# Attention blocks ordered half batch by half batch, with rows in four slots and four tiles routed behind the last block

### Which function is being tuned?

```python
# x: (4, 1024, 128), 16 heads of 8; 8 experts of width 512, the top 2 of each token
scores = einsum('bhqd,bhkd->bhqk', q, k) / sqrt(8)        # q, k, v = split_heads(x @ w.T * s + b)
ctx = einsum('bhqk,bhkd->bhqd', softmax(scores), v)
x1 = layernorm(x + ctx @ w_o.T * s_o + b_o)
pr, idx = top_k(x1 @ Wr + br, 2); w = softmax(pr)         # routing
y = sum over the two experts e of w_e * ((silu(x1 @ W1[e] + b1[e]) * (x1 @ W2[e] + b2[e])) @ W3[e] + b3[e])
out = layernorm(x1 + y)
```

### Which lines change?

Blocks of a stage are now the four head groups of one half batch, so that every block has its own slot of rows: one query half (one transfer) and the group's keys (three). There are four slots; two of the key slots lie in the memory that half of the context buffer took, since the context now needs only two halves of a batch. `LAG` is 1: the tiles of a stage's half are routed in the next stage, and four are left at the end, in one round. GpSimd copies a group's values for every block instead of every second. The load of `x_all` moves from the SyncE queue to the ScalarE queue. The stages' loop bodies become 0, 1, (2, 3, 4), (5, 6) and 7.

```diff
-LAG = 2
+LAG = 1
+ROW_SLOTS = 4
...
         probs = sb("probs", [P, 2, GH, HALF])
-        ctx_all = sb("ctx_all", [P, 2, GROUPS, S])
+        spare = sb("spare", [P, 4 * GROUPS * HALF])[:, :]
+        ctx_all = spare[:, 0:2 * GROUPS * HALF].rearrange("p (a g t) -> p a g t", a=2, g=GROUPS)
+        k_more = spare[:, 2 * GROUPS * HALF:4 * GROUPS * HALF].bitcast(BF16).rearrange("p (n h t) -> p n h t", n=2, h=GH)
+        q_rows = [q_mem[n // 2][0:KROWS, n % 2, :] for n in range(ROW_SLOTS)]
+        k_rows = [k_mem[n][0:KROWS, :, :] for n in range(2)] + [k_more[0:KROWS, n, :, :] for n in range(2)]
...
-        PART_STEPS, PARTS_DMAS, ROWS_DMAS = 4, 2 * PARTS, 2 + PARTS
+        PART_STEPS, PARTS_DMAS, ROWS_DMAS = 4, 2 * PARTS, 1 + PARTS
...
         LAST = 4 * (MACROS - LAG)
-        last_banks = [[score[n // 2][:, n % 2, :] for n in range(4)], [block_ps[0], block_ps[1], acc, misc]]
-        rounds = [[(LAST + 4 * n + rr, rr, last_banks[n][rr]) for rr in range(4)] for n in range(2)]
-        last_rows = [xrow, xrow_last]
+        last_tiles = [(LAST + rr, rr, score[rr // 2][:, rr % 2, :]) for rr in range(4)]
...
-                    (1, LAG, True, False, False, False), (LAG, LAG + 1, True, True, True, False),
+                    (LAG, LAG + 1, True, True, True, False),
                     (LAG + 1, MACROS - LEAD, True, True, False, False),
                     (MACROS - LEAD, MACROS - 1, False, True, False, False), (MACROS - 1, MACROS, False, True, False, True)):
...
-            def load_rows(grp, slot, stored):
-
-                sp.wait_ge(s["parts_out"], stored * PARTS_DMAS * 16)
-                b, g = grp // GROUPS, grp % GROUPS
-                heads = bass.ds(g * GH, GH)
-
-                for half in range(2):
-                    sp.dma_start(q_rows[slot][0:ROWS, half, :],
-                                 q_dram[bass.ds(b, 1), :, :, half, heads, :].rearrange("b i d h q -> (b i d) (h q)").unsqueeze(1)
-                                 .to_broadcast([PARTS * D, PARTS, GH * HALF])).then_inc(rows_ready[slot], 16)
+            def load_rows(m, uu, stored):
+
+                hold(sp, s["parts_out"], stored * PARTS_DMAS * 16, s["sp_passed"])
+                b, half, heads = m // 2, m % 2, slice(uu * GH, (uu + 1) * GH)
+                sp.dma_start(q_rows[uu][0:ROWS, :],
+                             q_dram[bass.ds(b, 1), :, :, bass.ds(half, 1), heads, :].rearrange("b i d n h q -> (b i d n) (h q)").unsqueeze(1)
+                             .to_broadcast([PARTS * D, PARTS, GH * HALF])).then_inc(rows_ready[uu], 16)
                 for i in range(PARTS):
-                    sp.dma_start(k_rows[slot][i * PARTS * D:(i + 1) * PARTS * D, :, :].rearrange("r h t -> r (h t)"),
+                    sp.dma_start(k_rows[uu][i * PARTS * D:(i + 1) * PARTS * D, :, :].rearrange("r h t -> r (h t)"),
                                  k_dram[bass.ds(b, 1), :, :, heads, :].rearrange("b d j h t -> (b d j) (h t)")
-                                 ).then_inc(rows_ready[slot], 16)
...
             sp.wait_ge(s["consts_k"], 2)
-            load_rows(0, 0, 2)
-            load_rows(1, 1, 2)
-            sp.dma_start(x_all[:, :, :], x.rearrange("(t p) h -> p t h", p=P)).then_inc(s["ld_x"], 16)
+            for uu in range(2):
+                load_rows(0, uu, 2)
             store_parts(2, parts_first[2])
-            load_max(0, 0, 0)
+            sp.wait_ge(s["dump_sent"], 16)
+            sp.wait_ge(s["parts_out"], LEAD * PARTS_DMAS * 16)
+            for uu in range(2, 4):
+                sp.dma_start(k_rows[uu][ROWS:KROWS, :, :], k_rows[0][ROWS:KROWS, :, :]).then_inc(rows_ready[uu], 16)
+                load_rows(0, uu, 2)
+            load_max(0, 0)
             sp.dma_start(w1[:, :, :], W1.rearrange("e d f -> d e f")).then_inc(s["ld_ffn"], 16)
             sp.dma_start(wb[:, :, 0:DFF], W2.rearrange("e d f -> d e f")).then_inc(s["ld_ffn"], 16)
...
-                load_max(4 * m + 1, 0, 1)
-                load_max(4 * m + 2, 1, 0)
-                if rows:
-
-                    sp.wait_ge(score_ready[1], (4 * m + 2) * KT)
-                    load_rows(2 * m + 2, 0, m + LEAD if proj else 2 * B)
-                load_max(4 * m + 3, 1, 1)
-                if proj:
-                    if more:
-                        load_xT(m + LEAD + 1)
-                    store_parts(m + LEAD)
-                if rows:
-                    load_max(4 * m + 4, 0, 0)
-                    sp.wait_ge(score_ready[1], (4 * m + 4) * KT)
-                    load_rows(2 * m + 3, 1, m + LEAD if proj else 2 * B)
+                for uu in range(4):
+                    if uu == 3 and proj:
+                        if more:
+                            load_xT(m + LEAD + 1)
+                        store_parts(m + LEAD)
+                    if rows or uu < 3:
+                        load_max(4 * m + uu + 1, (uu + 1) % 4)
+                    if rows:
+                        hold(sp, score_ready[1], (4 * m + uu + 1) * KT, s["sp_passed"])
+                        load_rows(m + 1, uu, m + LEAD if proj else 2 * B)
...
             max_T(0)
+            pe.wait_ge(rows_ready[1], ROWS_DMAS * 16)
             for i in range(MAX_BLOCKS // 2):
-                max_block(1, 0, 1, i)
...
-                        if kt == KT // 2 and half == 0 and not (last and uu == 2):
-                            pe.wait_ge(rows_ready[1 - slot], (m + 1 + slot) * ROWS_DMAS * 16)
+                        if kt == KT // 2 and not (last and uu >= 2):
+                            at, more = (uu + 2) % 4, (uu + 2) // 4
+                            pe.wait_ge(rows_ready[at], ((m + more + 1) * ROWS_DMAS + (1 if at > 1 else 0)) * 16)
                         max_blocks(block_plan[kt][:1])
                         if kt == 0:
                             pe.wait_ge(s["max_rows"], (u + 1) * 16)
-                        scores(u, kt, 0, slot, half)
+                        scores(u, kt, 0, slot)
...
                             epi_ranks(e - 1, (uu - 1) % 4, misc, e)
                         max_blocks(block_plan[kt][2:3])
-                        if kt == 1 and half == 0:
-                            pe.wait_ge(v_ready[slot], m + 1)
+                        if kt == 1:
+                            pe.wait_ge(v_ready[uu % 2], 2 * m + uu // 2 + 1)
                         if kt > 0:
-                            weigh(u, kt - 1, slot)
+                            weigh(u, kt - 1, uu % 2)
                         elif not (opening and uu == 0):
-                            weigh(u - 1, KT - 1, (uu - 1) // 2 % 2)
+                            weigh(u - 1, KT - 1, (uu - 1) % 2)
                         max_blocks(block_plan[kt][3:])
                         if kt == 1 and proj:
...
-            upto = [LAST + 4, LAST + 8]
-            each(epi_transpose, 0)
-            each(epi_back, 0, upto[0])
-            each(epi_out, 0)
-            each(epi_transpose, 1)
-            each(epi_x1T, 0, last_rows[0])
-            each(epi_logits, 0)
-            each(epi_back, 1, upto[1])
-            each(epi_out, 1)
-            each(epi_ranks, 0, upto[0])
-            each(epi_x1T, 1, last_rows[1])
-            each(epi_logits, 1)
-            each(epi_ranks, 1, upto[1])
-
+            each(epi_transpose)
+            each(epi_back, LAST + 4)
+            each(epi_out)
+            each(epi_x1T, xrow_last)
+            each(epi_logits)
+            each(epi_ranks, LAST + 4)
...
-            def keep_context(u):
-
-                act.wait_ge(s["pv_done"], (u + 1) * KT)
-                b, g, half = u // 8, (u % 8) // 2, u % 2
-                nc.scalar.copy(ctx_all[:, b % 2, g, bass.ds(half * HALF, HALF)], acc[:, :]).then_inc(s["ctx_ready"], 1)
+            def keep_context(m, g):
+
+                act.wait_ge(s["pv_done"], (4 * m + g + 1) * KT)
+                nc.scalar.copy(ctx_all[:, bass.ds(m % 2, 1), g, :].rearrange("p a t -> p (a t)"), acc[:, :]).then_inc(s["ctx_ready"], 1)
...
+
+            act.wait_ge(rows_ready[0], ROWS_DMAS * 16)
+            act.dma_start(x_all[:, :, :], x.rearrange("(t p) h -> p t h", p=P)).then_inc(s["ld_x"], 16)
             act.wait_ge(s["dump_sent"], 16)
             act.wait_ge(s["parts_out"], LEAD * PARTS_DMAS * 16)
...
-            fetches(rounds[0])
-            whole(normalise, rounds[0])
...
-            first_norms(rounds[0], False, last_rows[0])
-            whole(normalise, rounds[1])
-            whole(route, rounds[0])
-            choose(rounds[0])
-            whole(residual, rounds[1])
-            whole(place, rounds[0], last_rows[0])
-            first_norms(rounds[1], True, last_rows[1])
-            whole(route, rounds[1])
-            choose(rounds[1])
-            whole(place, rounds[1], last_rows[1], 4)
+            fetches(last_tiles)
+            whole(normalise, last_tiles)
+            whole(residual, last_tiles)
+            first_norms(last_tiles, True, xrow_last)
+            whole(route, last_tiles)
+            choose(last_tiles)
```

(139 more changed lines are left out.)

2 lines of the change are left out of this document (removed).

### What does the profiler show before the change?

The page is one execution under the profiler, slowest core; times in us unless marked ns, Lnnn a source line. Parts: engine busy times, 40 slices in busy tenths (PEclk is TensorE's granted clock), DMA queues, the critical chain, the costliest instruction groups (busy, mean ns, idle before and its releaser), DMA issues.

```text
span 1217.5 us, 24639 instructions
## 1 busy us (share of the span) xinstructions
PE 1070.6 (88%) x6468; PEld 475.7 (39%) x6469; DVE 914.6 (75%) x2499; ACT 691.4 (57%) x1069; POOL 356.3 (29%) x755
## 2 busy tenths in 40 slices
PE   3589999999999999899999989999984399999970
PEld 1022222222333333233332222232233399999960
DVE  3578888888888889688888868888737366666656
ACT  1016666666666766566666656666762255555534
POOL 5001101011333433233332222332235233333335
PEclk8559999999999999899999989999985599999985
DMA  4740111102012011101202010110020344444436
GB/s 117 173 157 1 40 37 40 40 12 65 6 45 77 13 45 40 44 5 44 70 11 44 7 44 7 42 46 8 18 67 13 108 154 158 160 156 162 157 119 174
DMA packets 65444, 83.02 MB, mean 68 GB/s; under 512 B 11984, under 2 KB 46544, under 8 KB 64208
## 3 DMA queue, kind: packets, MB, share of 16 engines
q1 hardware_dynamic: 59424, 72.39, 20.8%
q0 software_dynamic: 4496, 9.52, 2.4%
q10 hardware_dynamic: 1440, 0.14, 0.1%
HBM read 39.31 MB, written 18.43 MB: 47 GB/s over the span
## 4 chain that ended last, share of the span: by engine, by line
PE 79%; DVE 9%; issue 3%; DMA 3%; SPq 2%; POOL 2%; ACT 0%; POOLq 0%; DVEq 0%; ACTq 0%
PE block_ps L412 22%; PE acc L437 20%; PE score L426 15%; PE score L594 10%; DVE block_max L802 6%; PE block_ps L602 3%; PE acc L602 2%; PE misc L445 1%; PE misc L403 1%; DMA k_mem<-k_dram 1%; POOL sum_scale L1310 1%; DMA ctx_all<-in_xT 1%; PE misc L454 0%; PE misc L419 0%; PE misc L404 0%
## 5 line engine op out<-in xcount | busy, mean ns | idle before, releaser
L802 DVE TENSOR_REDUCE block_max<-block_ps 128x1 f32<-128x512 f32 x1024 | 664.6, 683 | 141.4 <-PE block_ps L412 129.4
L695 ACT ACTIVATE probs<-score 128x1024 f32<-128x1024 f32 x512 | 502.4, 1022 | 302.4 <-PE score L426 301.9
L412 PE MATMUL block_ps<-k_mem,q_mem 72*128 72x512 bf16 x1024 | 392.5, 400 | 46.9 <-DMA k_mem<-k_dram 23.4
L426 PE MATMUL score<-q_mem,k_mem 75*128 75x512 bf16 x1024 | 308.3, 383 | 0.3 <-ACT probs L695 0.2
L437 PE MATMUL acc<-probs,v_grp 128*9 128x512 f32 x2048 | 272.0, 603 | 0.4 <-ACT probs L695 0.4
L412 PEld LDWEIGHTS block_ps<-k_mem,q_mem 72*128 72x128 bf16 x1024 | 95.6, 99 | 448.4 <-DVE block_max L802 406.6
L426 PEld LDWEIGHTS score<-q_mem,k_mem 75*128 75x128 bf16 x1024 | 100.8, 99 | 81.1 <-ACT probs L695 6.5
L594 PE MATMUL score<-xT_s,k_mem 128*128 128x128 f32 x960 | 122.3, 279 | 4.2 <-DVE xT_s L1045 2.0
L594 PEld LDWEIGHTS score<-xT_s,k_mem 128*128 128x128 f32 x960 | 114.8, 195 | 7.0 <-ACT k_mem L723 6.3
L1295 POOL DMA_INDIRECT y_disp<-y_s,dest_s x72 | 68.6, 953 | 156.8 <-DVE y_s L1064 132.3
L728 ACT ACTIVATE probs<-score,k_mem 128x128 f32<-128x128 f32 x192 | 54.7, 368 | 71.1 <-PE score L594 71.1
(11 more groups left out here) (243 smaller groups left out, 901.6 us busy)
## 6 DMA issues: line engine op xcount, KB each, us to landing
k_mem<-wb SPq DMA_DIRECT2D x48, 324.0 KB
q_mem<-q_dram SPq DMA_DIRECT2D x32, 288.0 KB
k_mem<-k_dram SPq DMA_DIRECT2D x48, 192.0 KB
q_mem<-wb SPq DMA_DIRECT2D x24, 324.0 KB
x_s<-x_disp SPq DMA_DIRECT2D x72, 65.0 KB
ctx_all<-y_disp SPq DMA_DIRECT2D x16, 256.0 KB, 4.1
q_dram<-parts SPq DMA_DIRECT2D x18, 128.0 KB, 2.4
k_dram<-parts SPq DMA_DIRECT2D x18, 128.0 KB, 2.3
```

What stands on the lines that cost most here:

```text
L412: nc.tensor.matmul(block_ps[n][:, :], q_rows[slot][0:ROWS, half, q:q + P], k_rows[slot][0:ROWS, h, n * HALF:(n + 1) * HALF], start=True, s ...
L426: ins = nc.tensor.matmul(score[pr][:, hh, :], k_rows[slot][:, h, kt * P:(kt + 1) * P], q_rows[slot][:, half, h * HALF:(h + 1) * HALF], sta ...
L695: nc.scalar.activation(probs[:, kt % 2, 2 * pr:2 * pr + 2, :], score[pr][:, :, :], ACT.Exp, scale=SCALE).then_inc(exp_done[pr], 1)
L802: nc.vector.tensor_reduce(block_max[:, odd, i % 2, i // 2:i // 2 + 1], block_ps[i % 2][:, :], AX.X, ALU.max).then_inc(s["max_done"], 1)
```

### How fast was the old version?

| | before |
|---|---|
| time, median of 3 (lowest to highest) | 1220.29 us (1219.24 to 1224.24) |
| the profiled execution: its own time, its span | 1219.33 us, 1217.5 us |
| busy over the span: PE, DVE, ACT, POOL | 88%, 75%, 57%, 29% |
| chain that ended last: PE, DVE, issue, DMA | 79%, 9%, 3%, 3% |
| 391 to 491 us (stage 3): PE busy, granted clock, DMA share | 99.22 us, 1.00, 0.15 |
| 491 to 597 us (stage 4): PE busy, granted clock, DMA share | 102.05 us, 0.95, 0.13 |
| 903 to 945 us (last tiles): PE busy, DVE busy, granted clock | 19.44 us, 29.70 us, 0.51 |
| row loads: k_mem<-k_dram, q_mem<-q_dram | 48 of 192 KB, 32 of 288 KB |

### What was expected?

TensorE was taken to set the pace through the attention blocks, with gains and losses at the edges: -2 opening, +7 jumps, +1.5 tiles, -17 tail, sum -10.5 us, so 1210 us, range 1202 to 1222 us.

### Faster or slower?

The edit saved 1.1% of the run time.

The changed kernel takes 1206.03 us, the median of four runs (1205.67 to 1210.14), against 1219.76 us for the kernel before on the same chip: a ratio of 0.989 (95% interval 0.9855 to 0.9925). The profiled execution took 1205.67 us, with a span of 1203.5 us.

What follows compares the result with a forecast made beforehand.

Steps and rivals of the forecast that it cites:

- Blocks untouched: In the 32 attention blocks, extra row transfers should not show on DMA engines about 15% busy; a block stays at 25.4 us.
- The feared delay of 0.6 us in each block: GpSimd's value copies or early row loads delay TensorE in 32 blocks: 19 us lost, about 1229 us; slower given 0.10.
- A third jump: Stages 2 to 4 share one loop, so three jumps back instead of two, 7 to 8 us lost each: +7 us.
- Tiles moved into stage 1: Four tiles moved into stage 1 cost a few tenths of a us each: +1.5 us.
- Tail: After the blocks, the second round's placing and in-between work go and the deviation is joined: together 17 us less.
- The second round's placing at the end: Last placement ends at 944.5 us; the second round's share after 933.5 goes: 10.7 us saved.
- the second round's work between steps of the first: In the tail, the second round's normalising and residual work between the first's steps goes: about 3 us by estimate.
- joining four additions and four powers on GpSimd into one of each: Tail deviation becomes one operation for four tiles, where sum and power took 2.5 us each: about 3.5 us saved.
- Opening: First maximum waits 9.4 us for rows; one of five slot transfers goes, 288 of 1,152 KB: about 2 us saved.

### Why was the prediction right, and which of its terms were mis-sized?

The main cause of the measured gain: with tiles routed one stage behind their blocks instead of two, one round of four last tiles is left instead of two. The stretch from the last context copy to the first expert matmul fell from 62.4 to 46.9 us. In the kernel before with its second round left out, and with it the six expert steps of its tokens that come behind this stretch, it was 47.1 us.

- **Blocks untouched.** The forecast was that 50% more row traffic and four slots would leave a block's 25.4 us alone. They did: blocks without tiles to route stayed at 25.37 us while the DMA share of the block stretch rose from 0.14 to 0.20, and with each reload of a slot in the stages cut to one row per transfer the kernel took 1204.6 us against 1206.0. The feared delay of 0.6 us in each block by GpSimd's copies and the row loads did not come.
- **A third jump, forecast +7 us.** Putting stages 2, 3 and 4 in one loop adds a jump back at the step from stage 2 to 3, and the two intervals of context copies there went from 52.0 to 58.1 us, +6.1. With the three stages written out as straight code the kernel took 1190.0 us; first to last context copy fell by 13.5 us for two jumps, and the jump left in that run, from stage 5 to 6, still showed intervals of 31.7 and 27.9 us. Of one such jump 4.9 us are TensorE standing idle; about 2 us, by estimate, are lost in the 4 us in which it then works at a granted clock of 0.50. The Trainium skill, "Runtime: NRT & Kernel Launch", section "Instruction fetch mechanics", says that a taken branch to code outside the engine's current pages has to fetch it before going on. That agrees with the 2.4 to 5.5 us in which VectorE waited for nothing the profile shows; no run isolated whether the fetch itself fills this time.
- **Tiles moved into stage 1, forecast +1.5 us.** From the first context copy to the eighth took 0.9 us longer.
- **Tail, forecast -17 us, measured -15.5.** The forecast had three terms. The second round's placing at the end was put at 10.7 us, and from the first normalised row to the end of placing the stretch fell from 24.1 to 11.2 us, 12.8 us for this term and the next. The next, the second round's work between steps of the first, was a guess of 3 us; by that reading it was about 2. The third, joining four additions and four powers on GpSimd into one of each, was put at 3.5 us, and the time from the aggregate of the statistics to the first normalised row did fall by 3.4 us (5.1 to 1.7), but only about half of it for the reason given. Splitting them again in the changed kernel cost 1.6 us there. The rest belonged to the round: the additions took 2.5 us in the kernel before, beside VectorE's copies for the second round's tiles, and 0.75 us with that round left out. The powers took 2.13 us, not the 2.5 that the forecast read. Another 0.7 us was lost ahead of the deviation (0.3) and behind placing (0.4), which the forecast put at nothing.
- **Opening, forecast -2 us, measured -4.1.** The step was that a slot's load falls by 288 of 1,152 KB, a quarter of its bytes. The mis-sized term is this one: from the first issue to the landing of the first rows it took 12.3 us with five transfers and 8.0 with four, a third less. In the changed kernel, holding back the second slot's load did not make the first rows land sooner (8.0 us again), and putting the 2 MB load of the tokens back on its old queue left the landing at 38.2 us, where it was. So there neither sharing with the second slot nor the place of that load sets the start. Why one transfer was worth more than its bytes stays open.

The terms as measured: -4.1 in the opening, +7.3 over the blocks (+6.1 the new jump, +0.9 the tiles of stage 1, +0.3 the rest), -15.5 in the tail, and -1.7 behind the first expert matmul, which was not forecast. Its cause is open; runs of the changed kernel with nothing edited behind that point took 248.4 to 251.0 us for it, against 250.8 in the changed kernel and 252.5 before. Together -14.0 us of span, and -13.7 us of measured time against a forecast of -10.5. The two large terms came out within 1.5 us each, and the doubled opening is the largest miss. The time landed inside the range with errors of both signs: the tail gave 1.5 us less than forecast, the opening and the blocks 3.3 us more, and the last 1.7 us came from a stretch that the forecast left out.

### What carries over to other kernels?

Count the jumps back when stages are folded into a loop: here one cost 6 to 7 us, and adding one gave back more than a third of what a shorter tail had gained. A transfer or an operation is priced by what it measures on its own, not by its share of bytes, nor by a duration that was read beside other work. When the tail behind a pipelined body is a chain of small dependent steps, draining one round fewer pays even where the rounds overlap: here 15.3 us of 62.4.

### What did the runs show of the hardware?

A stall costs more than its idle time, and a shorter one need not cost less. Behind a jump VectorE stood still for 5.1 us with full row loads and for 2.4 us with one-row loads. TensorE fell idle at about 386.6 us in both, and its granted clock fell from 1.00 to 0.50 before it resumed. It then worked at half clock for about 4 us (391.5 to 395.5 us) in the first case and about 10 us (388.8 to 398.7 us) in the second, before full speed came back; the two blocks around the jump took 58.11 and 58.05 us.

The same four additions on GpSimd took 2.52 us in the kernel before, while VectorE added and copied the next four tiles beside them, and 0.75 us in both runs in which it did not: the kernel before without its second round, and the changed kernel with the deviation in four steps.
